# Convolution kernel: the normalising pass of block 1 moves from ScalarE to VectorE for four images

**Trace summary.** The page is one execution under the profiler, slowest core; times in us unless marked ns, Lnnn a source line. Parts: engine busy times, 40 slices in busy tenths (PEclk is TensorE's granted clock), DMA queues, the critical chain, the costliest instruction groups (busy, mean ns, idle before and its releaser), DMA issues. The chain is left out here.

```text
span 208.7 us, 7748 instructions
## 1 busy us (share of the span) xinstructions
PE 199.1 (95%) x3184; PEld 130.8 (63%) x3184; DVE 132.0 (63%) x312; ACT 151.3 (72%) x185; POOL 104.6 (50%) x327
## 2 busy tenths in 40 slices
PE   7999998999999999999979999999999989999991
PEld 2445455436765876678857796688777755555550
DVE  2854884995999499787996989157834472631000
ACT  2089897925999389969884989589639867995323
POOL 6213123318676657687757786578447155800000
PEclk9999999999999999999999999999999999999998
DMA  6979993003405999429742231642273306334555
GB/s 229 415 274 403 319 411 152 0 0 97 112 2 115 364 371 379 121 100 336 265 110 116 58 113 37 204 94 66 55 201 94 113 3 204 91 115 121 184 147 158
DMA packets 12371, 35.21 MB, mean 169 GB/s; under 512 B 2288, under 2 KB 2544, under 8 KB 12336
## 3 DMA queue, kind: packets, MB, share of 16 engines
q1 hardware_dynamic: 12176, 34.45, 49.6%
q10 hardware_dynamic: 160, 0.26, 0.5%
HBM read 17.93 MB, written 16.78 MB: 166 GB/s over the span
## 5 line engine op out<-in xcount | busy, mean ns | idle before, releaser
L1112 PE MATMUL acc<-lo,w_hi 64*64 64x512 f16 x672 | 78.8, 379 | 0.0
L1112 PE MATMUL acc<-hi,w_hi 64*64 64x512 f16 x672 | 77.9, 379 | 0.0
L1112 PE MATMUL acc<-hi,w_lo 64*64 64x512 f16 x672 | 77.5, 379 | 0.0
L854 ACT ACTIVATE stage<-acc,out_bias,unscale 128x512 f32<-128x512 f32 x56 | 42.6, 772 | 24.5 <-PE acc L1112 24.0
L1112 PE MATMUL acc<-hl,w_hi 64*64 64x374 f16 (+1 forms) x432 | 44.9, 328 | 0.0
L1112 PEld LDWEIGHTS acc<-hi,w_lo 64*64 64x64 f16 x672 | 35.4, 107 | 10.4
L1112 PEld LDWEIGHTS acc<-lo,w_hi 64*64 64x64 f16 x672 | 35.1, 107 | 9.8
L766 DVE SCALAR_TENSOR_TENSOR lo<-x,rstd,hi 128x1040 f16<-128x1040 f32 (+1 forms) x28 | 36.2, 1301 | 7.8 <-ACT hi L840 7.8
L1112 PEld LDWEIGHTS acc<-hi,w_hi 64*64 64x64 f16 x672 | 34.4, 107 | 9.3
L831 ACT ACTIVATE x<-x,neg_mean 128x1040 f32<-128x1040 f32 (+1 forms) x28 | 32.4, 1167 | 2.6 <-DVE x L760 2.6
L840 ACT ACTIVATE hi<-x,rstd 128x1040 f16<-128x1040 f32 (+1 forms) x28 | 32.7, 1173 | 1.0 <-POOL rstd L542 0.4
(11 more groups left out here) (130 smaller groups left out, 236.4 us busy)
## 6 DMA issues: line engine op xcount, KB each, us to landing
out<-stage SPq DMA_DIRECT2D x39, 256.0 KB, 3.2
x<-x SPq DMA_DIRECT2D x8, 715.0 KB, 8.1
x<-x SPq DMA_DIRECT2D x8, 552.5 KB, 9.6
x<-x SPq DMA_DIRECT2D x8, 455.0 KB, 8.7
out<-stage SPq DMA_DIRECT2D x7, 512.0 KB, 2.7
x<-x SPq DMA_DIRECT2D x8, 390.0 KB, 6.4
out<-stage SPq DMA_DIRECT2D x20, 128.0 KB, 2.7
w_base<-w SPq DMA_DIRECT2D x1, 256.0 KB, 9.5
```

The source lines that it names most:

```text
L854: nc.scalar.activation(to, acc[:, bank, :], ACT.Identity, bias=out_bias[n][:, 0:1], scale=unscale1[n][:, 0:1]).then_inc(evicted, 1)
L1112: mm = nc.tensor.matmul(acc[H * j:H * j + H, turn.bank, 0:rows * cols].rearrange("p (y x) -> p y x", x=cols), w[lanes, col:col + H], rhs[l ...
```

**Old kernel.**

- time, median of 3 runs: 213.11 us (211.41 to 214.11)
- the profiled execution: 210.46 us, of which the span is 208.7 us
- PE busy: 199.1 us (95%)
- ACT (ScalarE) busy: 151.3 us (72%)
- DVE (VectorE) busy: 132.0 us (63%)
- POOL (GpSimd) busy: 104.6 us (50%)

**Computes.**

```python
def gn(v, G=16, eps=1e-5):          # group norm without gain and bias, float32
    g = v.reshape(B, G, C // G, H, W)
    m, s = g.mean((2, 3, 4)), g.var((2, 3, 4))
    return ((g - m) / sqrt(s + eps)).reshape(v.shape)

x = x + fft_conv3x3(gn(x), w0) + b0   # block 0: x is (8, 32, 128, 128)
x = x + conv3x3(gn(x), w1, pad=1) + b1  # block 1: 32 channels to 32
```

**Patch.** For images 4 to 7 VectorE now normalises each piece in place in one pass (add the negative mean, multiply by 1/deviation, float32), which needs 1/deviation as well as the mean. ScalarE only rounds the piece to fp16, and VectorE takes the low half as a plain subtraction of two tensors instead of multiply and subtract. The scheduler has the new items, so the order on all engines is computed anew.

```diff
+NORMALISED = (4, 5, 6, 7)
...
+            if n in NORMALISED:
+                item(n, ("d1", n, p), "dve", one_pass("dve", rows * SIDE), ("pad1", n), ("rstd", 1, n), *([("d1", n, p - 1)] if p else []))
+                item(n, ("hi1", n, p), "act", one_pass("act", rows * SIDE) - 90, ("d1", n, p), *([("hi1", n, p - 1)] if p else []),
+                     *([("done1", n - 2)] if n - 2 >= WHOLE[1] else []))
+                item(n, ("lo1", n, p), "dve", 200 + 1.045 * rows * SIDE, ("hi1", n, p), *([("lo1", n, p - 1)] if p else []))
+                continue
             item(n, ("d1", n, p), "act", one_pass("act", rows * SIDE), ("pad1", n))
...
+            def normalise(n, p):
+                r0, rows = pieces_of(n)[p]
+                area = xs[n % XB][:, r0:r0 + rows, :]
+                dve.wait_ge(pad1_ready, n + 1)
+                dve.wait_ge(rstd_ready[1], n + 1)
+                nc.vector.tensor_scalar(area, area, neg_mean[1][n][:, 0:1], rstd[1][n][:, 0:1], ALU.add,
+                                        ALU.mult).then_inc(normalised, 1)
+
             def low1(n, p):
                 r0, rows = pieces_of(n)[p]
                 dve.wait_ge(hi1_ready, place["hi1"][n, p])
+                if n in NORMALISED:
+                    nc.vector.tensor_tensor(lo1[n % 2][:, r0:r0 + rows, :], xs[n % XB][:, r0:r0 + rows, :],
+                                            hi1[n % 2][:, r0:r0 + rows, :], ALU.subtract).then_inc(lo1_ready, 1)
+                    return
...
-                act.wait_ge(d1_ready, place["d1"][n, p])
+                act.wait_ge(normalised if n in NORMALISED else d1_ready, place["d1"][n, p])
...
-                                     scale=rstd[1][n][:, 0:1]).then_inc(hi1_ready, 1)
+                                     scale=1.0 if n in NORMALISED else rstd[1][n][:, 0:1]).then_inc(hi1_ready, 1)
```

More of the change, by code:

```diff
@@ L401, in conv_blocks @@
              for kind in ("evict", "add", "lo0", "lo1", "hi0", "hi1", "d0", "d1", "op0", "op1")}
+    for engine in ("act", "dve"):
+        place["d1"].update({name[1:]: k + 1 for k, name in enumerate(m for m in order[engine] if m[0] == "d1")})
     evicted_all = {n: max(place["evict"][n, k] for k in range(CH1)) for n in range(images)}
@@ L479, in conv_blocks @@
         d0_ready, hi0_ready, lo0_ready = sem("d0_ready"), sem("hi0_ready"), sem("lo0_ready")
-        d1_ready, hi1_ready, lo1_ready = sem("d1_ready"), sem("hi1_ready"), sem("lo1_ready")
+        normalised, d1_ready, hi1_ready, lo1_ready = sem("normalised"), sem("d1_ready"), sem("hi1_ready"), sem("lo1_ready")
         guarded, scaled, folded = sem("guarded"), sem("scaled"), sem("folded")
@@ L779, in _ @@
                         rstat=region_stats, pad1=fill_edges, region=summed_moments, copy=copy, var=variance_of, rstd=mended, op0=normalise0, op1=normalise1, fold=fold,
-                         power=power_of_two, lo0=low0, lo1=low1, wscale=scale_weights)
+                         power=power_of_two, d1=normalise, lo0=low0, lo1=low1, wscale=scale_weights)
             nc.vector.memset(zeros[:], 0.0).then_inc(zeros_ready, 1)
```

**After the run.** The kernel now needs 0.65% more time.

The kernel with the change took 213.44 us, the median of 20 runs, against 212.23 us for the kernel before, which was run again beside it 20 times. The medians differ by 1.21 us. The ratio of the two, which leaves out one run of 216.13 us at a lower granted clock, is 1.0065, 95% interval 1.0045 to 1.0086: slower by 0.65%, about 1.4 us. The profiled execution took 213.48 us (span 211.7 us) against 210.46 us (span 208.7 us).

The account below looks back on a forecast made before the run. TensorE was taken to bound the kernel where the change acts. From 213.1 us, 0.5 us off for ScalarE and 0.8 us on for VectorE's passes gave +0.3 us, so 213.4 us, range 210.8 to 216.2 us.

Parts of the forecast that it names:

- TensorE bounds the kernel, and its only waits are those for GpSimd's moments, 2.6 us: Where the change acts, TensorE is the bound, waiting only three times, ahead of the group-sum matmuls, 2.6 us in all.
- ScalarE's relief is worth nothing directly: Taking 16 mean subtractions of 1.154 us, 18.5 us, off ScalarE gains nothing directly, as TensorE never waits for ScalarE.
- TensorE doesn't wait for the high half: The high half starts some 1 us later but is ready several microseconds ahead of its first matmul, so costs nothing.
- About 1.05 us for a pass, 17 us in all: VectorE's 16 added passes of 1040 elements, sized from 0.538 us for 520 elements: about 1.05 us each, 17 us.
- 0.5 us off for the roomier ScalarE, 0.8 us on for VectorE's passes, +0.3 us: Net change in TensorE's 2.6 us of waits for GpSimd's moments: 0.5 us less, 0.8 us more, so +0.3 us.
- the first term: The 0.5 us taken off TensorE's waits for the roomier ScalarE.
- Low-half passes hold GpSimd's small operations and the new ones will too: VectorE's low-half passes slowed two GpSimd operations, about 1.9 us lost; more long passes make such meetings more likely.
- The strongest way to slower: Added VectorE passes delay images 5 to 7's statistics, stretching GpSimd's chain 1.9 us each: 5.7 us, 218.8 us.
- The new order can also part the meetings: The recomputed order may separate existing overlaps of VectorE's long passes with GpSimd's small operations; no separate size given.

**Why the time came out slightly above no change.**

**The main cause is the time of the added passes on VectorE.** The change adds 16 normalising passes of 0.82 us, 12.8 us, to VectorE in the stretch where VectorE also makes what TensorE waits for: the additions of block 0 and the region statistics, from which GpSimd makes the moments (the sums that become mean and deviation). These moments then come late for TensorE's group sums, the matmuls that sum them over the channels of a group. With these passes cut to one row each (0.3 us) and the order and waits untouched, the kernel took 211.76 us, ratio 1.0007 (0.9976 to 1.0037), where the full change took 1.0065 (1.0045 to 1.0086); from image 4's group sums to the last matmuls it needed 93.95 us, as the kernel before (94.00 us), and not 95.95 us. The five GpSimd operations that make the moments took as long with the emptied passes (2.96 us for image 7) as with the full ones (2.97 us), but began 2.00 us sooner: what the full passes cost is that the work ahead of the moments comes later, 1.50 us by image 7's last addition and 0.50 us by the statistics behind it.

**"TensorE bounds the kernel, and its only waits are those for GpSimd's moments, 2.6 us": right.** From 100 us on they were 3.9 us afterwards, and from the end of image 7's wait to the last matmuls it was 31.92 us in both kernels. The end moves with these moments.

**"ScalarE's relief is worth nothing directly": right, and so was that TensorE doesn't wait for the high half.** ScalarE was busy 18.0 us less, and even with VectorE's added passes cut to one row each the stretch was that of the kernel before (93.95 against 94.00 us). That the high half is ready several microseconds ahead does not follow from the absence of a wait, which says only that it is not late. What the prediction left out is that ScalarE's queue now stands behind VectorE: in the kernel after ScalarE idled 3.1 us in two waits for normalising passes, and in a run with VectorE held and its additions moved ahead, evictions queued behind such a wait cost 2.4 us of TensorE's weight loads.

**"About 1.05 us for a pass, 17 us in all": mis-sized.** It was 0.82 us for 1040 elements, 12.8 us in all. The pass of 520 elements took 0.538 us and doubling it counts its fixed part twice. The last pass of image 5, cut to 65 elements, took 0.30 us, and 0.81 us whole: by these two (0.81 - 0.30) / 975 = 0.52 ns for an element.

**"0.5 us off for the roomier ScalarE, 0.8 us on for VectorE's passes, +0.3 us": this is the step that missed, on an amount.** No run shows anything for the first term. The two together came to 1.95 us in the two traces, and to 1.4 us by the ratio of 1.0065 (1.21 us between the medians). The predicted 213.4 us agrees with the measured 213.44 us by luck, because it started from the 213.1 us of three runs; against 212.23 us, from 20 runs of the kernel before, the +0.3 us was about 1 us too small.

**"Low-half passes hold GpSimd's small operations and the new ones will too": right as a mechanism, but no full account of the loss.** With VectorE held while GpSimd made the moments of images 5 to 7, the five operations took 1.3 us instead of 3.2 (image 7, kernel before) or 3.4 us (image 6, kernel after). But both kernels pay for this: the hold took the kernel before to 0.9902 (0.9863 to 0.994) and the kernel after only to 1.0001 (0.997 to 1.0033), and by the traces they were 1.88 us apart with it and 1.95 us without. At image 6 the five operations took 1.28 us longer after the change (3.42 us against 2.14) and TensorE's sums stood about 1.15 us earlier, so that it waited 1.14 us. With the added passes emptied they still took 3.18 us, as low-half passes fell on them all the same, but they began 1.25 us sooner, because three passes of 2.31 us no longer stood in VectorE's queue ahead of image 6's last addition. At image 7 they took no longer after the change (2.97 us against 3.17), but one pass, 0.82 us, held a memset of GpSimd (0.67 us instead of 0.12) for which image 7's statistics wait.

**"The strongest way to slower: the passes delay the statistics of images 5 to 7 and stretch GpSimd's chain by 1.9 us at each, 5.7 us": it came in part.** Counted from image 4's group sums, the five operations of images 5 and 6 began no later than before (1.01 and 0.42 us sooner), and those of image 7 began 2.15 us later. Only image 6's were stretched, by 1.28 us. In all it was 1.95 us.

**"The new order can also part the meetings": it didn't.** The scheduler, whose table has GpSimd's moments at a fixed 1.6 us, however long VectorE holds them, put three group sums about 1.15 us earlier in TensorE's order. Putting these sums back left the time at 1.0059 (1.0026 to 1.0091): the wait of 1.14 us at image 6 went, and one of 1.01 us at image 5 came. In the kernel before, the same early sums alone cost 1.0% (ratio 1.010, 1.0066 to 1.0134). With the new order and the added passes cut to one row, they cost nothing. The order is thus a real lever, but undoing it doesn't undo the change's loss.

What stays open: how the 1.50 us by which image 7's last addition comes late divide between the time that the passes take in VectorE's queue and GpSimd operations that they hold elsewhere (the weight folding, for one). No run took the one away without the other.

**What to carry to other kernels.**

Work moved from an engine that nobody waits for to one that makes what the bounding engine waits for can be a loss, as here, even when the engine that takes it is idle for over a third of the span (VectorE, 63% busy before): look at which small chain the bounding engine stands for, and at what each engine has queued ahead of that chain. When VectorE and GpSimd share a chain, try letting VectorE idle while GpSimd does its part: holding VectorE for three chains took 1.0% off the kernel before, more than the 0.65% that the change cost. A cure in one queue has to be tried as a run: with VectorE held and four additions put ahead of the passes in front of them, TensorE's weight loads waited 2.4 us for ScalarE's evictions in place of 2.5 us for the additions, and the time did not move.

**What the runs showed of the hardware.**

A low-half pass, which reads two tensors, holds GpSimd's small tensor operations but not its memsets; a normalising pass, which reads one, holds the memsets too. VectorE and GpSimd of the kernel before:

```profile
124.84 1.24 DVE L766 SCALAR_TENSOR_TENSOR lo<-x,rstd,hi 128x1040 f16<-128x1040 f32 x1
...
124.86 0.15 POOL L944 MEMSET x<- 32x33 f32 x1
125.07 0.15 POOL L945 MEMSET x<- 32x34 f32 x1
125.31 0.82 POOL L504 TENSOR_TENSOR square<-mvs 128x1 f32<-128x1 f32 x1
```

The memsets take their usual 0.15 us within the pass, and the multiplication ends at 126.13 us, just behind the pass (126.08 us). In the kernel after, a memset under a normalising pass took 0.67 us and ended at 169.23 us, just behind the pass (169.17 us). The Trainium skill, "SBUF — State Buffer", section "SBUF: two separate sides", has VectorE and GpSimd take one pair of ports in turn as an exclusive lock, and says of a VectorE operation with two SBUF inputs that it contends only with GpSimd operations that read SBUF. The trace agrees on both counts: the held operations end 0.05 and 0.06 us behind the pass, and the memset, which reads nothing, runs through the low-half pass.
